# Output projection of a gated FFT layer: 64 remaining channels as two pixel halves on two halves of TensorE's rows

### What does this kernel compute?

```
def layer1(x, fft_filter, w_in, w_dw, w_out):       # x normalised by groups before
    t = einsum('bchw,oc->bohw', x, w_in)             # 384 -> 384 channels
    t = irfft2(rfft2(8x8 blocks of t) * fft_filter)
    t = depthwise 3x3 convolution of t with w_dw
    x1, x2 = t[:, :192], t[:, 192:]
    g = gelu(x1) * x2                                # 192 channels
    return einsum('bchw,oc->bohw', g, w_out)         # 192 -> 384 channels
x = x + layer1(group_norm(x))
```

### What does the change do?

The rest weights are loaded twice, to partitions 0 to 63 and 64 to 127. ScalarE's gelu of the rest writes to a side buffer in partitions 64 to 127, and the copy of the other factor is left out. VectorE makes the rest's product in two halves of the pixels, the first into partitions 0 to 63, the second in place in partitions 64 to 127. TensorE does both pixel halves of one output tile in one step, with the rest's two matmuls on 64 rows each, and VectorE adds both halves in the step after it.

```diff
-                         (wo[:, 0, :], wout[0:P]), (wo[0:REST, 1, :], wout[P:H2]),
+                         (wo[:, 0, :], wout[0:P]), (wo[0:REST, 1, :], wout[P:H2]), (wo[REST:, 1, :], wout[P:H2]),
...
-                nc.gpsimd.memset(wo[REST:, 1, :], 0.0).then_inc(t_zeroed, 1)
...
-            OUT_AT = {5: (0, 2), 6: (1, 2), 7: (2, 2), 0: (3, 3), 1: (4, 3), 2: (5, 3)}
-            SUM_AT = {6: (0, 2), 7: (1, 2), 0: (2, 3), 1: (3, 3), 2: (4, 3), 3: (5, 3)}
+            OUT_AT = {5: (0, 2), 7: (1, 2), 1: (2, 3)}
+            SUM_AT = {6: (0, 2), 0: (1, 3), 2: (2, 3)}
...
-            aside = xs[0:REST, 2, 2, :]
+            aside = xs[REST:2 * REST, 2, 2, :]
...
-                def project_out(b, c, s, w):
+                def project_out(b, c, s, m):
                     g = b * NC + c
-                    m, h = w // 2, w % 2
                     n = W if tail(c) else HALF
-                    from_ = 0 if tail(c) else h * HALF
-                    if w == 0:
+                    of = slice(m * P, (m + 1) * P)
+                    if m == 0:
                         pe.wait_ge(gated, g + 1)
-                    after(pe, summed, g * OUTS + w - 1)
-                    to = out_ps[w % 2][:, 0:n]
-                    nc.tensor.matmul(to, wo[:, 0, m * P:(m + 1) * P], y[:, s, 0, from_:from_ + n], start=True, stop=False)
-
-                    nc.tensor.matmul(to, wo[:, 1, m * P:(m + 1) * P], y[:, s, 1, from_:from_ + n],
-                                     start=False, stop=True).then_inc(out_ready, 1)
+                    after(pe, summed, g * OUTS + 2 * m)
+                    for h in range(1 if tail(c) else 2):
+                        nc.tensor.matmul(out_ps[h][:, 0:n], wo[:, 0, of], y[:, s, 0, h * HALF:h * HALF + n], start=True, stop=False)
+
+                    for h in range(1 if tail(c) else 2):
+                        own = slice(h * REST, (h + 1) * REST)
+                        last = nc.tensor.matmul(out_ps[h][:, 0:n], wo[own, 1, of], y[own, s, 1, h * HALF:h * HALF + n],
+                                                start=False, stop=True)
+                    last.then_inc(out_ready, 1)
...
                             if j == GELU_REST_AT:
                                 act.wait_ge(tapped, (2 * g + 1) * CHAIN)
-                                nc.scalar.activation(y[0:REST, s, 1, 0:n], y[0:REST, s, 1, 0:n], ACT.Gelu
-                                                     ).then_inc(rest_done, 1)
-                            if j == ASIDE_AT:
+
                                 after(act, gated, g)
-                                nc.scalar.copy(aside[:, 0:n], y[REST:2 * REST, s, 1, 0:n]).then_inc(rest_done, 1)
+                                nc.scalar.activation(aside[:, 0:n], y[0:REST, s, 1, 0:n], ACT.Gelu).then_inc(rest_done, 1)
...
-                    nc.vector.tensor_tensor(y[0:REST, s, 1, 0:n], y[0:REST, s, 1, 0:n], aside[:, 0:n],
-                                            ALU.mult).then_inc(gated, 1)
+
+                    m = n if tail(c) else HALF
+                    last = nc.vector.tensor_tensor(y[0:REST, s, 1, 0:m], y[REST:2 * REST, s, 1, 0:m], aside[:, 0:m], ALU.mult)
+                    if not tail(c):
+                        last.then_inc(first_rest, 1)
+                        dve.wait_ge(first_rest, b * C + c + 1)
+                        last = nc.vector.tensor_tensor(y[REST:2 * REST, s, 1, m:n], y[REST:2 * REST, s, 1, m:n], aside[:, m:n],
+                                                       ALU.mult)
+                    last.then_inc(gated, 1)
...
-                    dve.wait_ge(out_ready, g * OUTS + w + 1)
+                    dve.wait_ge(out_ready, g * T + w // 2 + 1)
...
-                            w, past = SUM_AT[j]
-                            if chunk_at(b, k, past):
-                                add_residual(*chunk_at(b, k, past), place(b, odd, past), w)
+                            m, past = SUM_AT[j]
+                            for w in (2 * m, 2 * m + 1):
+                                if chunk_at(b, k, past):
+                                    add_residual(*chunk_at(b, k, past), place(b, odd, past), w)
```

More of the change, by code:

```diff
@@ L1018, in _ @@
                     last.then_inc(t_scales, 1)
-                pe.wait_ge(f_weights, 16 * 8)
+                pe.wait_ge(f_weights, 16 * 9)
                 nc.tensor.matmul(filter_ps, spread, half_filter, start=True, stop=True).then_inc(filter_ready, 1)
@@ L1062, in _ @@
                                        gram_ps[b][own].rearrange("p (r s j) -> p s r j", s=2, j=HC)[:, s]).then_inc(t_qk, 1)
-                act.wait_ge(f_weights, 16 * 8)
+                act.wait_ge(f_weights, 16 * 9)
                 nc.scalar.copy(wi_high[:], wi_raw).then_inc(wi_split, 1)
@@ L1127, in _ @@
                 pool.wait_ge(t_placed_zero, 1)
-                nc.gpsimd.memset(wo[REST:, 1, :], 0.0).then_inc(t_zeroed, 1)
-                pool.wait_ge(t_zeroed, 2)
+                pool.wait_ge(t_zeroed, 1)
                 pool.wait_ge(wi_split, 1)
@@ L1269, in two_layers @@
             NORMALISE_AT, HIGH_AT = {0: 0, 2: 1, 3: 2}, {1: 0, 3: 1, 6: 2}
-            GELU_REST_AT, ASIDE_AT, GELU_AT, GATE_AT = 0, 1, 3, 4
+            GELU_REST_AT, GELU_AT, GATE_AT = 0, 3, 4
             TAPS_AT = {5: (0, 0, 3, 1), 6: (0, 3, 6, 1), 7: (0, 6, 8, 1), 0: (1, 0, 2, 2), 1: (1, 2, 4, 2), 2: (1, 4, 6, 2),
                        3: (1, 6, 8, 2)}
-            OUT_AT = {5: (0, 2), 6: (1, 2), 7: (2, 2), 0: (3, 3), 1: (4, 3), 2: (5, 3)}
-            SUM_AT = {6: (0, 2), 7: (1, 2), 0: (2, 3), 1: (3, 3), 2: (4, 3), 3: (5, 3)}
+            OUT_AT = {5: (0, 2), 7: (1, 2), 1: (2, 3)}
+            SUM_AT = {6: (0, 2), 0: (1, 3), 2: (2, 3)}
             x_high, x_low = high, low
@@ L1308, in two_layers @@
             freed = sem("f_freed")
-            gated = sem("f_gated")
+            gated, first_rest = sem("f_gated"), sem("f_first_rest")
             out_ready = sem("f_out")
@@ L1469, in slot @@
                         if j in OUT_AT:
-                            w, back = OUT_AT[j]
+                            m, back = OUT_AT[j]
                             if chunk_at(b, k, back):
-                                project_out(*chunk_at(b, k, back), place(b, odd, back), w)
+                                project_out(*chunk_at(b, k, back), place(b, odd, back), m)
                 over_slots(pe, slot)
@@ L1527, in centre @@
                         wait_window(b, c)
-                        after(act, out_ready, (g - 1) * OUTS)
+                        after(act, out_ready, (g - 1) * T)
                         after(act, freed, g)
@@ L1667, in gate @@
                     nc.vector.tensor_tensor(y[:, s, 0, 0:n], acc[:, 0:n], y[:, s, 0, 0:n], ALU.mult).then_inc(freed, 1)
-                    dve.wait_ge(rest_done, 2 * g + 2)
+                    dve.wait_ge(rest_done, g + 1)
                     dve.wait_ge(freed, g + 1)
-                    nc.vector.tensor_tensor(y[0:REST, s, 1, 0:n], y[0:REST, s, 1, 0:n], aside[:, 0:n],
-                                            ALU.mult).then_inc(gated, 1)
+                    m = n if tail(c) else HALF
[6 more added lines that the diff above has]
+                    last.then_inc(gated, 1)
                 def add_residual(b, c, s, w):
```

### What does the profiler show before the change?

How to read it: one execution, slowest core, us unless ns; L and a number is a source line. 1 busy time by engine, 2 the same in 40 slices (tenths; PEclk the granted TensorE clock), 3 DMA queues, 4 the chain that set the end, 5 groups by cost and what they waited for, 6 DMA issues and landing times. The chain is left out here.

```text
span 3895.1 us, 57128 instructions
## 1 busy us (share of the span) xinstructions
PE 3460.1 (89%) x18375; PEld 2779.2 (71%) x18375; DVE 3353.9 (86%) x3368; ACT 2795.9 (72%) x3932; POOL 2926.2 (75%) x1269
## 2 busy tenths in 40 slices
PE   0199999999999999999999689998999998999997
PEld 0187878778777878788788568887676665767664
DVE  5789999999999999999999856665788887878888
ACT  0178888888888888898889622225777776777774
POOL 0178999999898998989889745555777776777775
PEclk9999999999999999999999799999999999999998
DMA  8621212121221212121221379995223333233232
GB/s 326 248 75 63 73 62 73 62 78 63 70 80 63 74 63 72 70 72 65 75 72 48 107 260 383 379 382 196 96 113 129 145 116 117 108 146 135 110 127 101
DMA packets 193735, 496.40 MB, mean 127 GB/s; under 512 B 12820, under 2 KB 88868, under 8 KB 187300
## 3 DMA queue, kind: packets, MB, share of 16 engines
q1 hardware_dynamic: 178260, 440.31, 30.8%
q10 hardware_dynamic: 15312, 54.11, 3.4%
HBM read 306.82 MB, written 152.17 MB: 118 GB/s over the span
## 5 line engine op out<-in xcount | busy, mean ns | idle before, releaser
L801 DVE SCALAR_TENSOR_TENSOR banks<-u,taps,banks 128x1024 f32<-128x1024 f32 x1344 | 1676.5, 1286 | 39.9 <-ACT banks L641 21.5
L757 POOL TENSOR_TENSOR pool_y<-pool_y,product 128x1024 f32<-128x1024 f32 x512 | 1265.4, 2472 | 185.4 <-ACT product L641 123.8
L1606 POOL TENSOR_TENSOR p_x<-p_x,f_product 128x1024 f32<-128x1024 f32 (+1 forms) x272 | 616.2, 2265 | 190.0 <-ACT f_product L1518 163.5
L641 ACT ACTIVATE product<-u,taps 128x1024 f32<-128x1024 f32 x640 | 734.3, 1175 | 1.6 <-POOL pool_y L757 1.6
L547 PE MATMUL banks<-x_high,wq_high 128*128 128x512 f32 x1728 | 728.0, 421 | 0.5 <-ACT product L618 0.5
L547 PE MATMUL banks<-x_high,wq_low 128*128 128x512 f32 x1728 | 685.9, 397 | 0.0
L547 PE MATMUL banks<-x_low,wq_high 128*128 128x512 f32 x1728 | 684.1, 396 | 0.0
L1659 DVE SCALAR_TENSOR_TENSOR banks<-f_u,taps,banks 128x1024 f32<-128x1024 f32 (+1 forms) x510 | 626.9, 1229 | 8.9 <-ACT banks L1518 1.2
L635 ACT COPY u<-banks 128x512 f32<-128x512 f32 x576 | 350.2, 608 | 166.1 <-PE banks L547 166.1
L547 PEld LDWEIGHTS banks<-x_low,wq_high 128*128 128x128 f32 x1728 | 326.4, 189 | 79.8
L1138 POOL TENSOR_TENSOR low<-loaded,high 128x1024 fp32r<-128x1024 f32 x96 | 228.9, 2412 | 192.3 <-ACT high L1077 192.3
(11 more groups left out here) (194 smaller groups left out, 6922.1 us busy)
## 6 DMA issues: line engine op xcount, KB each, us to landing
st_x<-in_x SPq DMA_DIRECT2D x16, 3072.0 KB, 10.2
loaded<-v_scratch SPq DMA_DIRECT2D x32, 1536.0 KB, 11.9
p_x<-in_x SPq DMA_DIRECT2D x32, 1536.0 KB, 14.8
x_scratch<-p_x ACTq DMA_DIRECT2D x32, 1536.0 KB, 13.1
loaded<-x_scratch SPq DMA_DIRECT2D x32, 1536.0 KB, 9.6
p_x<-x_scratch SPq DMA_DIRECT2D x30, 1536.0 KB, 6.7
out<-p_x SPq DMA_DIRECT2D x30, 1536.0 KB, 5.6
a_x<-in_x SPq DMA_DIRECT2D x29, 1536.0 KB, 7.0
```

The costliest lines, as they stand in the source:

```text
L641: return nc.scalar.activation(image(to), shifted(t, tap), ACT.Copy, scale=taps[:, t, tap:tap + 1])
L757: nc.gpsimd.tensor_tensor(to, to, product[:, ADDED.index((e, i)) % PRODUCTS], ALU.add).then_inc(pooled, 1)
L801: nc.vector.scalar_tensor_tensor(image(to), shifted(t, tap), taps[:, t, tap:tap + 1], image(acc[d % 2]), ALU.mult, ALU.add).then_inc(done, 1)
L1606: nc.gpsimd.tensor_tensor(to, to, product[:, i % PRODUCTS, 0:height(c) * W], ALU.add).then_inc(pooled, 1)
```

### How long did it take before?

| what | value |
|---|---|
| time, median of 3 | 3896.84 us |
| profiled execution, own time | 3896.94 us |
| its span | 3895.1 us |
| TensorE busy, whole span | 3460.1 us (89%) |
| VectorE busy | 3353.9 us (86%) |
| GpSimd busy | 2926.2 us (75%) |
| ScalarE busy | 2795.9 us (72%) |
| granted TensorE clock, mean | 0.978 |

### Faster or slower?

Change in run time: +0.42%.

The changed kernel takes 3914.25 us (median of six runs, 3911.04 to 3918.82) against 3898.9 for the kernel before, run beside it: the ratio is 1.0042, 95% interval 1.0029 to 1.0055. It is slower by 15 us; 30 us faster was forecast.

The account below looks back on a forecast made before the run. TensorE was taken to come closest to being the bound; of 1.3 us saved in a slot, 0.9 us was carried over 33 slots, 30 us less, giving 3867 us, range 3842 to 3896.

Parts of the forecast that it names:

- TensorE is the fullest engine and saves 1.3 us a slot: Second-layer slot: TensorE busy 33.99 of 36.3 us; partly overlapping remainder matmuls save 0.43 us a tile, 1.3 us a slot.
- 0.9 of the 1.3 us a slot reach the end: Per slot, 0.9 us of TensorE's saving carries to the next slot; over 33 slots, 30 us.
- a filter behind two sums: VectorE's filter step, which TensorE waits for, comes about 0.6 us later because both sums of a tile precede it.
- The one product becomes two, 0.2 us more: VectorE's rest product of 1.22 us becomes two in a row, about 0.2 us more.
- the case that the row halves do not overlap: TensorE's output matmuls stay 10.3 us, sums and bunched steps add about 0.3 us a slot: 3907 us; slower had chance 0.12.
- full overlap: TensorE's two row halves overlap fully: 2.6 us leave the slot, VectorE's order holds about 1 back, near 3845 us; no own chance.

### Why was the prediction wrong?

**What decided it.** The change has two parts that work against each other: two row halves for the rest of 64 channels, which shorten TensorE's work, and a new order, a whole output tile with two matmuls per half in one step and both its sums in the step behind. With the new order alone, on the old matmuls, the kernel took 3932.4 us against 3896.4, 36 us more; with everything the change brings it is 15 us above before (3914.25 against 3898.9), so the halves and what goes with them give back some 20 us of the 36. The order costs about 1.1 us in each slot (37.33 and 37.46 us in place of 36.26) and 4.6 us at the end. The main cause of the slowdown is this order.

**TensorE is the fullest engine and saves 1.3 us a slot: the size came out, partly by luck.** It saved 1.4 us: the stretch with one output tile takes 5.23 us, and 5.69 with the new order on the old matmuls, 0.46 us a tile. But the forecast let only one instruction of each remainder matmul overlap, 0.43 us. In fact the pair takes 1.06 us, the same as a single 64-row matmul takes when it is kept apart from the other (1.05). So the halves overlap fully, 0.86 us, and about 0.2 us for each of the two changes between 128-row and 64-row matmuls, which the forecast did not have, takes 0.4 back. Two errors cancel. The Trainium skill, in "TensorE: Matmul & The Clock Gate", section "The mechanism", says that matmuls in different row groups run at the same time; the 1.06 us of the pair agree.

**0.9 of the 1.3 us a slot reach the end: this is the step that failed.** The ordinary slot went from 36.26 to 36.23 us, so next to nothing arrived. The forecast let all of TensorE's saving count and charged 0.4 us against it, less than the 0.6 us for a filter behind two sums and the 0.2 us for a second product that it named itself. Both terms of that sum were wrong. About half of TensorE's time counts: when the kernel before was given 2.58 us less of it in each slot, by leaving out half of the rest's matmuls, its slot fell by 1.34 us and the time by 40 us. By that rate 1.4 us would give some 0.7 us a slot in the old order; in the new order, at a granted clock of 1.00, the slot is 37.02 us with the old matmuls and 36.23 with the whole change, 0.8 us. And the order by itself costs 0.76 us at that clock, 1.1 on the mean. Of these 1.1 us, 0.6 are the filter: it starts 9.03 us into the slot in place of 8.44, as forecast, and with only the second sum of each tile moved behind it, it was back at 8.44 us and the slot fell to 35.64. TensorE used to do half a tile's matmuls in the step in which it now waits for that filter: its wait there is 1.39 us, 0.34 before. Another 0.4 us are the clock, which the forecast did not have: with the order alone it was 0.95 in 15 of 24 steady slots, and those took 37.6 us in place of 37.0; before, all 24 had 1.00.

**The one product becomes two, 0.2 us more: the cost was in another place.** The two take 0.69 us each in an ordinary slot, as forecast. But the second starts within 0.01 us of a GpSimd operation that excludes it. In 4 of 32 slots GpSimd came first, the product took 2.90 us, and the slots grew by 7.9 us together: by 1.1 and 1.3 us where the clock was the same as before, by 2.7 us in the two in which it fell to 0.91 as well. With the two products moved ahead of the gate, away from that instant, the long slots were gone and the kernel took 3908.11 us, 11 us above before in place of 15.

**The end of the kernel was not in the sum.** It takes 4.3 us more. Half of that lies after the last product: there TensorE waits 0.4 to 0.5 us for VectorE to empty both banks before it starts the next tile, and the granted clock is 0.54 in place of 1.00. The other half was not traced to a cause.

**The ways it could come out otherwise were priced wrongly.** The forecast had 3907 us, 0.3 us a slot more, for the case that the row halves do not overlap. They overlap, and it is slower; and the new order on the old matmuls, which is that case, took 3932.4 us. For full overlap it had 3845 us. They do overlap fully, but the changes of row height take 0.4 of the 0.86 us of a tile, only about half of what is left counts, and the order takes that. With the products moved and the second sum behind the filter together, the kernel takes 3897.46 us, no different from before (1.0004, 0.9995 to 1.0014): two edits of VectorE's order take the slowdown away.

What stays open: under 0.2 us of what the order alone costs a slot was not split further; why the clock fell in some slots and not in others with the same waits; and the kernel with both edits loses again, at the border of the images and at the end, the 8 us that its steady slots win, for a reason not looked into.

### What carries over to other kernels?

A saving on the fullest engine counts only with the order in which it is bought: where several engines take turns every few microseconds, put a price on each operation that now stands ahead of another engine's wait, and on the engine's own work that no longer fills that wait. If a change joins a new order and a new instruction, try the order by itself with the old instruction. Look at the granted clock slot by slot before a longer slot is put down to a wait alone. Cutting one VectorE instruction in two opens a gap in which GpSimd can go first; look what GpSimd starts at that instant.

### What did the runs show of the hardware?

- Two float32 matmuls on 64 rows each, on the two halves of TensorE's rows and into two banks, took 1.06 us together, one alone 1.05. Each change between 128-row and 64-row matmuls cost about 0.2 us. The same four matmuls in alternating order, without the overlap and with two changes more, took 4.12 us in place of 2.87.
- VectorE's product of two SBUF tiles and GpSimd's subtraction of two SBUF tiles excluded each other for a whole instruction; 0.01 us decided whether VectorE lost 2.2 us or GpSimd 0.55 us.
- After 3.28 us without work TensorE's next transform took 1.62 us, at the lower clock level, and the slot was 2.7 us longer; after 3.29 us in another slot it took 0.88 us, at the higher level, and the slot was 1.33 us longer.
- With the new order alone, TensorE waited 1.0 and 0.9 us near the start of each slot. In 15 of 24 slots it then ran a part of the slot at the lower level (granted clock 0.95 over the slot), and these were 0.6 us longer than the nine others. With waits of 0.3 and 0.9 us, before, all 24 slots kept the higher level.
